# The first 36 microseconds of a fused attention and feed-forward kernel: loads, context scale and token norms in another order

**Trace summary.** How to read it: one execution, slowest core, us unless ns; L and a number is a source line. 1 busy time by engine, 2 the same in 40 slices (tenths; PEclk the granted TensorE clock), 3 DMA queues, 4 the chain that set the end, 5 groups by cost and what they waited for, 6 DMA issues and landing times.

```text
span 604.1 us, 11462 instructions; the slowest of 8 cores (599.7 to 604.1 us)
## 1 busy us (share of the span) xinstructions
PE 506.9 (84%) x3796; PEld 378.9 (63%) x3796; DVE 418.5 (69%) x1217; ACT 404.3 (67%) x792; POOL 264.8 (44%) x465
## 2 busy tenths in 40 slices
PE   0796877898998999999999899999997978677746
PEld 0354655576777786877778678778785858352224
DVE  2958844686788778687777777956656883648953
ACT  1393555768767767867876784785686746699780
POOL 2000436258448645727735854774682221125100
PEclk9997979999999999999999999999998989998988
DMA  7202011000200200200100000010173000000000
GB/s 218 102 2 105 3 44 64 2 1 17 88 2 2 105 1 1 105 1 2 71 37 1 5 32 1 1 37 1 53 202 141 0 2 2 0 2 0 1 0 17
DMA packets 5754, 22.20 MB, mean 37 GB/s; under 512 B 1216, under 2 KB 2368, under 8 KB 4288
## 3 DMA queue, kind: packets, MB, share of 16 engines
q1 hardware_dynamic: 5168, 20.88, 10.1%
q10 hardware_dynamic: 528, 0.59, 0.5%
HBM read 21.21 MB, written 0.26 MB: 36 GB/s over the span
## 4 chain that ended last, share of the span: by engine, by line
issue 26%; PE 21%; ACT 18%; DVE 11%; POOL 8%; POOLq 6%; DVEq 5%; ACTq 3%; DMA 1%; SPq 0%
PE pS L865 8%; PE pM L865 7%; POOL kx L466 5%; ACT pT_cross L702 4%; ACT xp L642 4%; PE pO L865 4%; DVEq L1385 3%; ACTq L645 2%; DVE bnst_k L1371 2%; ACT stage L608 2%; POOLq L477 2%; POOLq L475 2%; ACT nat L580 2%; DVE w16m L1360 1%; POOL nat L456 1%
## 5 line engine op out<-in xcount | busy, mean ns | idle before, releaser
L865 PE MATMUL pO<-pT_cross,v 128*128 128x256 f32 (+3 forms) x442 | 93.7, 362 | 0.0
L456 POOL TENSOR_SCALAR nat<-nat,minus_n,rstd_n 128x128 f32<-128x128 f32 x184 | 86.7, 486 | 4.4 <-issue 4.4
L865 PEld LDWEIGHTS pO<-pT_cross,v 128*128 128x128 f32 (+1 forms) x442 | 76.6, 191 | 8.0
L865 PE MATMUL pS<-kx,qk 128*128 128x512 f16 (+1 forms) x384 | 71.9, 338 | 7.2 <-POOL kx L466 4.8
L580 ACT ACTIVATE nat<-pM,gsp 128x256 f32<-128x256 f32 x82 | 36.1, 461 | 61.2 <-PE pM L865 59.2
L969 PE MATMUL pT<-ident,xp 128*128 128x128 f32 (+1 forms) x480 | 65.4, 276 | 2.2 <-ACT pT_cross L580 1.8
L642 ACT ACTIVATE xp<-pS,nmx,expscale 128x1601 f32<-128x1601 f32 x32 | 54.0, 1687 | 14.3 <-DVE nmx L1282 14.2
L865 PEld LDWEIGHTS pS<-kx,qk 128*128 128x128 f16 x384 | 35.1, 99 | 44.7 <-POOL kx L466 6.7
L1384 DVE TENSOR_REDUCE mx<-pS 128x1 f32<-128x1601 f32 x32 | 58.1, 1815 | 6.3 <-PE pS L865 6.2
L865 PE MATMUL pM<-w16m,ctx_space 128*128 128x256 f16 (+1 forms) x456 | 58.0, 277 | 3.6 <-ACT stage L608 2.0
L969 PEld LDWEIGHTS pT<-ident,xp 128*128 128x128 f32 (+1 forms) x480 | 55.2, 142 | 4.5 <-issue 2.6
(11 more groups left out here) (298 smaller groups left out, 1120.0 us busy)
## 6 DMA issues: line engine op xcount, KB each, us to landing
wraw<-wg SPq DMA_DIRECT2D x8, 1024.0 KB, 6.3
wraw<-wp SPq DMA_DIRECT2D x8, 512.0 KB, 7.0
nat<-factors SPq DMA_DIRECT2D x1, 2048.0 KB, 9.2
nat<-ctx_t SPq DMA_DIRECT2D x2, 800.5 KB, 11.0
w16m<-wsyn SPq DMA_DIRECT2D x1, 1024.0 KB, 7.3
w16m<-wout SPq DMA_DIRECT2D x1, 1024.0 KB, 10.0
stage<-w_small ACTq DMA_DIRECT2D x1, 512.0 KB, 6.9
wraw<-w_small SPq DMA_DIRECT2D x2, 256.0 KB, 11.8
```

Of the source, the lines that this page charges most:

```text
L456: i = pool.tensor_scalar(rows_[:, r, :], rows_[:, r, :], minus_n[:, r:r + 1], rstd_n[:, r:r + 1], ALU.add, ALU.mult)
L865: i = pe.matmul(o, a, b, start=first and n == 0, stop=last and n == len(pairs) - 1, skip_group_check=lax)
```

**Old kernel.**

| what | value |
|---|---|
| time, median of 3 runs | 607.25 us (606.31 to 607.48) |
| time of the profiled execution | 605.89 us |
| its span, slowest core (8 cores 599.7 to 604.1) | 604.1 us |
| PE busy | 506.9 us (84%) |
| PE weight load busy | 378.9 us (63%) |
| DVE busy | 418.5 us (69%) |
| ACT busy | 404.3 us (67%) |
| POOL busy | 264.8 us (44%) |

**Task.**

```python
# per sequence; x [256, 256], ctx [1601, 256]
x = x + fp8_attention(_layernorm(x), ctx)    # inside: ln = _ln(hidden, ln_w, ln_b), a second norm of the tokens;
                                             #   q, qx, k, v = fp8(ln / in_scale) @ W, kx, vx = ctx @ w_kv_x
x = x + factor_mix(_layernorm(x))
x = x + linear_attention(_layernorm(x), ctx, ctx, mask)
#   k = ctx @ Wk.T + bk ; v = ctx @ Wv.T + bv ; k' = relu(k @ Wkf.T) ; kv = k'.T @ v   (does not depend on x)
x = x + ternary_ffn(_layernorm(x))
```

**Modification.** Four things move, all ahead of the main loop.

- Loads: SyncE's queue now begins with the context's two halves, then the first package, the value bias, the mask, then the eight `wf` copies (which wait for GpSimd's memsets), then the other packages. ScalarE's queue has the tokens, the identity, the columns and then the small weights. The tokens get a semaphore of their own.
- VectorE: maxima of the context's first half, statistics of the tokens, maxima of the second half, then the context's scale with the first normalising between. The second norm's statistics stand behind the low part of the first context piece, its normalising behind the second piece.
- TensorE: five fill products in place of six, in three groups (1, 1, 3), on the tokens instead of on `wf`; the transposes of the tokens stand behind the second block of keys.
- ScalarE: the transposed tokens are taken behind the second block of keys; of the four scaled token blocks, two are made among the keys and two behind the first package's high parts.

```diff
-        NEARLY, NLATE = 3, 7
+        NEARLY, NLATE = 2, 7
 @@ SyncE
-            for dst, src in [(xres[:, 0, :, :], x.rearrange("(s p) h -> p s h", p=P)), (colv[:], cols), (ident[:], ident_in)]:
-                sp_.dma_start(dst, src).then_inc(early_in, 16)
             for k in range(KC):
                 sp_.dma_start(full_ctx[:, k * T:k * T + T], ctx_t[:, k * T:k * T + T]).then_inc(ctx_in[k], 16)
             load_package(0)
             for dst, src in [(bvv[:], bv_rows), (mask_sb[:], mask)]:
                 sp_.dma_start(dst, src).then_inc(mask_in, 16)
+            sp_.wait_ge(pool_ok, 1)
+            for h in range(8):
+                sp_.dma_start(bd_sb[LD * h:LD * h + LD, :, LF * h:LF * h + LF], wf).then_inc(bd_in, 16)
 @@ ScalarE
+            def token_block(c):
+                for k in range(KC):
+                    b = 6 * k + IN_BLOCK[c]
+                    i = copy(xs[:, c, k * S:k * S + S], xT[:, k, :], inv_in[:, b:b + 1])
+                i.then_inc(xs_ready, 1)
+            act.dma_start(xres[:, 0, :, :], x.rearrange("(s p) h -> p s h", p=P)).then_inc(x_in, 16)
+            for dst, src in [(ident[:], ident_in), (colv[:], cols)]:
+                act.dma_start(dst, src).then_inc(early_in, 16)
             act.dma_start(stage[:].rearrange("p a n -> p (a n)"), w_small[:, 1:3].rearrange("p m k h -> p (m k h)")).then_inc(small_in, 16)
             act.wait_ge(pool_ok, 1)
-            for h in range(8):
-                act.dma_start(bd_sb[LD * h:LD * h + LD, :, LF * h:LF * h + LF], wf).then_inc(bd_in, 16)
...
-            act.wait_ge(t_full[0], seen.next(t_full[0]))
-            for k in range(KC):
-                i = act.activation(xT[:, k, :], pT[0][:, k * S:k * S + S], ACT.Identity, ...)
-            i.then_inc(t_free[0], 1)
-            act.drain()
...
-                for k in range(KC):
-                    b = 6 * k + IN_BLOCK[c]
-                    i = copy(xs[:, c, k * S:k * S + S], xT[:, k, :], inv_in[:, b:b + 1])
-                i.then_inc(xs_ready, 1)
+                if c == 1:
+                    act.wait_ge(t_full[0], seen.next(t_full[0]))
+                    for k in range(KC):
+                        i = act.activation(xT[:, k, :], pT[0][:, k * S:k * S + S], ACT.Identity, ...)
+                    i.then_inc(t_free[0], 1)
+                    act.drain()
+                if c in (1, 3):
+                    token_block(c // 2)
...
                     if t == 1:
                         i.then_inc(w_hi, 1)
+                        token_block(2)
+                        token_block(3)
 @@ TensorE
+            def warm_up(n):
+                for _ in range(n):
+                    pe.matmul(pS[:, 3, :], ident[:], flat(xres[:, 0, :, :]), start=True, stop=True)
+            pe.wait_ge(x_in, 16)
             pe.wait_ge(early_in, 16 * NEARLY)
             pe.wait_ge(pool_ok, 1)
+            warm_up(1)
             pe.wait_ge(lsquares_ready, 1)
             pe.matmul(pM[:, 0:2], ones[:], lsquares[:], start=True, stop=True).then_inc(lsquares_full, 1)
-            pe.wait_ge(xn_ready, seen.next(xn_ready))
-            turn_x(xn)
+            warm_up(1)
             pe.wait_ge(ctx_top_ready, 1)
             pe.matmul(pO[:, 0:1], ones[:], wmax[:, 0, 0:1], start=True, stop=True).then_inc(ctx_top_full, 1)
-            pe.wait_ge(bd_in, 16 * 8)
-            stay_busy(WARM)
+            warm_up(3)
             pe.wait_ge(small_ready, 1)
             for c in range(4):
...
                 i.then_inc(s_full, 1)
+                if c == 1:
+                    pe.wait_ge(xn_ready, seen.next(xn_ready))
+                    turn_x(xn)
+            pe.wait_ge(bd_in, 16 * 8)
 @@ VectorE
-            dve.wait_ge(early_in, 16 * NEARLY)
             dve.wait_ge(pool_ok, 1)
-            layernorm(xres[:, 0, :, :], xn)
-            statistics_x(xn)
-            dve.wait_ge(lsquares_full, 1)
-            ts(ltop[:], pM[:, 0:2], TINY, ALU.max).then_inc(ltop_ready, 1)
-            apply_x(xn, xn)
-            dve.sem_inc(xn_ready, 1)
             context_maxima(0)
+            dve.wait_ge(x_in, 16)
+            statistics_x(xres[:, 0, :, :])
             context_maxima(1)
             dve.drain()
             dve.tensor_reduce(wmax[:, 0, 0:1], wmax[:, 0, 6:8], AX.X, ALU.max)
             dve.drain().then_inc(ctx_top_ready, 1)
-            (the small weights' scale linv from lroot, moved below)
+            dve.wait_ge(early_in, 16 * NEARLY)
+            dve.wait_ge(lsquares_full, 1)
+            ts(ltop[:], pM[:, 0:2], TINY, ALU.max).then_inc(ltop_ready, 1)
+            apply_x(xres[:, 0, :, :], xn)
             dve.wait_ge(ctx_top_full, 1)
             ts(ctx_top[:], pO[:, 0:1], TINY, ALU.max)
...
             dve.drain().then_inc(ctx_scaled, 1)
+            (linv from lroot, as above)
...
                     dve.drain().then_inc(lscale_ready, 1)
+                    statistics_x(xn)
+                if n == 1:
+                    apply_x(xn, xn)
+                    dve.sem_inc(xn_ready, 1)
```

More of the change, by code:

```diff
@@ L256, in build @@
         pS_all = pS[:, :, :].rearrange("p a b -> p (a b)")
-        early_in, small_in, late_in = sem("early_in"), sem("small_in"), sem("late_in")
+        early_in, small_in, late_in, x_in = sem("early_in"), sem("small_in"), sem("late_in"), sem("x_in")
         ctx_in = [sem(f"ctx_in{k}") for k in range(KC)]
@@ L516, in _ @@
             pool.drain().then_inc(pool_ok, 1)
-            pool.wait_ge(early_in, 16 * NEARLY)
-            x_rsqrt()
             x_rsqrt()
@@ L521, in _ @@
             pool.tensor_tensor(lroot[:], ltop[:], root_col[:], ALU.pow).then_inc(lroot_ready, 1)
+            x_rsqrt()
             normalise(0)
@@ L720, in _ @@
             act.wait_ge(early_in, 16 * NEARLY)
-            act.wait_ge(t_full[0], seen.next(t_full[0]))
-            for k in range(KC):
-                i = act.activation(xT[:, k, :], pT[0][:, k * S:k * S + S], ACT.Identity, bias=col["ln_b"][:, k:k + 1], scale=col["ln_w"][:, k:k + 1])
-            i.then_inc(t_free[0], 1)
-            act.drain()
             act.wait_ge(ctx_scaled, 1)
@@ L739, in _ @@
                 act.drain().then_inc(lk_ready, 1)
-                for k in range(KC):
-                    b = 6 * k + IN_BLOCK[c]
-                    i = copy(xs[:, c, k * S:k * S + S], xT[:, k, :], inv_in[:, b:b + 1])
-                i.then_inc(xs_ready, 1)
+                if c == 1:
+                    act.wait_ge(t_full[0], seen.next(t_full[0]))
+                    for k in range(KC):
+                        i = act.activation(xT[:, k, :], pT[0][:, k * S:k * S + S], ACT.Identity, bias=col["ln_b"][:, k:k + 1],
+                                           scale=col["ln_w"][:, k:k + 1])
+                    i.then_inc(t_free[0], 1)
+                    act.drain()
+                if c in (1, 3):
+                    token_block(c // 2)
             for t in range(TT + 2):
@@ L1476, in _ @@
             dve.drain().then_inc(ctx_scaled, 1)
+            dve.wait_ge(lroot_ready, 1)
+            ts(linv[:, 0:2], lroot[:], 1.0 / TOP, ALU.mult)
+            dve.drain()
+            dve.reciprocal(linv[:, 2:4], linv[:, 0:2])
+            dve.drain()
             def small_parts(c):
```

**Effect.** Change in run time: +0.48%.

The change made the kernel slower: 610.36 us median against 607.28 us, a ratio of 1.0048 (95% interval 1.003 to 1.0065), about 3 us. Executions in which some cores showed a lower granted clock are left out of this and every other ratio, but not out of the medians.

What follows compares the result with a forecast made beforehand. The prediction took VectorE's chain of early loads, token norms and context maxima to bound the start. Moving the norms out brings the matmul needing both engines 4.6 us sooner: 607.25 - 4.6 = 602.7 us, range 600.5 to 605.6.

Steps and rivals of the forecast that it cites:

- one chain of VectorE sets the time before the main loop: Before the main loop: VectorE waits for loads until 9.35 us, spends 6.3 us on token norms, then takes context maxima.
- the loads set the chain's start through the context alone: At the start: about 2.5 MB ahead of the package at 294 GB/s, context's second half estimated at 13.3 us.
- the scaled context begins at 17.1 us: After the second half lands: maximum 1.8 us, sum, normalising and scale 2 us; about 17.1 instead of 20.83 us.
- the fill products gate the keys, from 21.3 us: On TensorE: three fill products run from 16.2 to 21.3 us, so keys begin near 21.3 instead of 27.74 us.
- VectorE needs 13.9 us from the scaled context to its last step: Before the loop: 11.3 us before, plus second norm 2.1 and weight scale 0.5 us; 17.1 + 13.9 = 31.0 us.
- the main loop inherits what the start gains: Matmul needing TensorE and VectorE moves from 35.89 to about 31.3 us; the loop keeps the 4.6 us gain.
- The strongest way to the other side: Broken fill leaves TensorE at half speed through two key blocks, 5.2 us more, about 608.5 us; slower given 0.06.

**Why the prediction was wrong.**

The main cause: the change put the small loads that TensorE's stream begins with on ScalarE's DMA queue, while SyncE's queue held 6.4 and 8 KB packets of context and package. The queues shared by packets, 115 against 118 between 7 and 9.5 us, so that ScalarE's queue got 0.05 MB against 0.71. The columns landed at 16.99 us (the last early load had landed by 9.35 before) and the small weights at 20.14 us, and the scale of the context waited for both. Splitting the large loads into packets of a quarter the size, with queues, order and bytes as they were, brought the columns in at 8.89 us and the kernel from 1.0048 to 0.9966 times the time before. Holding back the first package's load until the small weights are in gave 0.9938.

Point by point:

- That one chain of VectorE sets the time before the main loop, and that the norms can leave it: right. With the new order on the engines but all loads as before, the kernel took 604.93 us, 0.9959 times the time before (0.9939 to 0.998). By that ratio the order is worth about 2.5 us; in the one profile of that kernel the sum over the weight maxima, the matmul that closes the start and needs both TensorE and VectorE, came 1.1 us sooner.
- That the loads set the chain's start through the context alone, 2.5 MB at 294 GB/s, second half in at 13.3 us: this is the step that failed. The context was even earlier than that, 11.51 us. But the sum treated two queues as one stream whose small members ride along, and looked only at the context. It put the wait for the 33 KB of columns and for the small weights, behind that for the context, at nothing, and these landed at 16.99 and 20.14 us. (The estimate does not add up from its own terms either: 2.5 MB at 294 GB/s are 8.5 us, and nothing is said of the other 4.8.) The traces of before could have warned: there the small weights stood first on their own queue, and the tokens, identity and columns ahead of the context on theirs, so none of them ever had to take turns with large packets for long.
- That the scaled context begins at 17.1 us, 3.8 us behind the second half: measured 25.07 us on the slowest core. Where the context was what came last, the 3.8 us were right: from the start of the second half's maximum it was 3.9 us with the loads as before (15.95 to 19.86 us, medians of the cores) and 3.9 us with the small packets (15.08 to 18.98). Where the small weights came last there is one more thing in the way that the prediction had nowhere: a fill product stands between the sum over the small weights and the sum over the context in TensorE's stream. In the changed kernel the one began at 21.55 us and the other at 23.84 us, and with the package held back it was 14.82 and 17.12 us. From these rows I estimate that it cost the changed kernel about 1.9 us; a kernel without it was not run. With the package held back the scaled context came at 18.34 us, near the forecast 17.1, but by other steps: the second half's maximum began at 11.53 us, and the small weights were in at 13.42 us.
- That the fill products gate the keys, from 21.3 us: not in the changed kernel, where the keys waited for the context's low part and began at 28.34 us, 3.27 us behind the scaled context. With the loads as before the fill did gate them on the slowest core, up to 25.42 us.
- That VectorE needs 13.9 us from the scaled context to its last step, so that part of the keys' gain is lost: right. From 25.07 us to the sum at 38.99 us are 13.9 us, and 13.9 us again (18.34 to 32.25, medians) with the package held back. The keys began no later than before over the cores (26.59 against 26.70 us), and yet this sum came 2.35 us later: before, TensorE's keys ended last ahead of it; now VectorE does, and TensorE stood idle for 1.57 us ahead of the sum.
- That the main loop inherits what the start gains: right in the main, with the sign of a loss. On the slowest cores it is 3.1 us at the sum over the weight maxima and 3.1 us in the span (607.2 against 604.1), which agrees partly by chance; by the medians of the cores it is 2.35 us and 3.7 us, and the 1.4 us between them are not explained.
- The strongest way to the other side was named wrongly. It had TensorE at half speed through the keys, 608.5 us. The first twelve key products took 2.75 us, 0.23 us each, where twice their time would be over 0.4 us; the kernel was slower for another reason, and that 608.5 lies near the measured time is luck.

With the loads alone changed and the engine order as before, the columns held up everything until 16.30 us and the sum came 7.7 us late. So the two halves of the change are of opposite sign, and the new order hides part of what the loads cost: of 7.7 us only 2.35 are left where the norms no longer stand in the chain.

**What to carry to other kernels.**

When loads are spread over two queues, list for each the time at which it lands, not the bytes in flight: a small load beside a queue of large rows got about one packet per packet of the other here, and waits behind everything ahead of it on its own queue. Put the loads with short rows that many engines wait for ahead of the large ones, or hold a large one that nobody needs yet until the small ones are in; a single wait on the issuing engine took the kernel from 1.0048 to 0.9938 times the time before, where the new order of the engines by itself gave 0.9959. And before an instruction is moved, see which waits the stream has ahead of it: the context's sum needed neither columns nor small weights, but stood behind both, and behind a fill product, in TensorE's stream. What the kernel takes with the context's sum ahead of them was not tried.

**What was not expected of the hardware.**

- Two queues with work shared the DMA engines by packets: 98 packets with 0.68 MB against 102 with 0.05 MB from 9.5 to 12 us, and 136 with 0.20 MB against 135 with 0.35 where the large loads had been split. It was not one for one at all times: from 4 to 7 us, while the tokens passed, with two rows of 1 KB for each partition, it was 93 packets with 0.49 MB against 247 with 0.22. In the kernel before, where the tokens were on SyncE's queue and the small weights on ScalarE's, the same window had 260 packets against 102, so the advantage went with the tokens' load and not with the queue. Why was not tried. And while the small weights ran out, with the large loads split, it was 247 against 52 from 9.5 to 12 us.
- Splitting the large loads cost the context 4.4 to 5 us in landing time (its halves in at 11.77 and 15.93 instead of 6.83 and 11.51 us on the slowest cores). I take part of it for the other side of the same sharing; less was also moved in all: 218 GB/s from 7 to 9.5 us instead of 306. In that kernel the context came last in the chain again, and the scaled context 0.6 us later than with the package held back (18.98 against 18.34 us, medians of the cores); the intervals of the two ratios, 0.9966 and 0.9938, overlap.
